# A contiguous, transposed copy of V for the weights-times-V products of the attention stage

### What does this kernel compute?

```python
q = (x @ wq.T).reshape(b, s, H, HD)      # H = 16, HD = 128; x is layer-normed
k = (x @ wk.T).reshape(b, s, H, HD)
v = (x @ wv.T).reshape(b, s, H, HD)
q = apply_rope(q, inv_freq)
k = apply_rope(k, inv_freq)
scores = jnp.einsum('bshd,bstd->bsht', q, k) / jnp.sqrt(jnp.float32(HD))
weights = jax.nn.softmax(scores, axis=-1)
attn = jnp.einsum('bsht,bstd->bshd', weights, v)
x = x + attn.reshape(b, s, HIDDEN) @ wo.T
x = x + ffn(layernorm(x))                # gate, up and down with uint8 weights
```

### Which lines change?

A new buffer `vre` holds V of the tile with t inside and d outside, contiguous. GpSimd fills it once for each tile, behind its 11 score products, with one copy that reads V with the step of 128 elements. All 16 second products, those of GpSimd and those of VectorE, read `vre` in place of `vt`. The buffer is single: the copy waits for the last second product of each engine of the tile before.

```diff
+        vre = sbc("vre", [128, 2048], BF16)
...
                 last_sc = max(M["prod_rd"])
                 M["sc_done"] = last_sc
+                M["vre_used"][bi] = M["vre_cp"] = em.do(
+                    "gpsimd", "tensor_copy", vre[:],
+                    bc_ap(vt[bi], 0, [[1, 128], [128, 16]]),
+                    waits=[("d_vr", M["vld"][bi]),
+                           ("gpsimd", M["atg_last"]),
+                           ("vector", M["atv_last"])])
...
                     pbc = bc_ap(pbf, hh * 16, [[0, 128], [1, 16]])
-                    vv = bc_ap(vt[bi], 0, [[1, 128], [128, 16]])
+                    vv = vre.ap().rearrange("p (d t) -> p d t", d=128)
                     pv = em.do(
                         peng, "tensor_tensor",
                         prod[pb].ap().rearrange("p (d t) -> p d t", d=128),
                         pbc, vv, ALU.mult,
                         waits=[("vector", pn), ("vector", M["prod_rd"][pb]),
-                               ("d_vr", M["vld"][bi])])
+                               ("gpsimd", M["vre_cp"])])
```

### Where does the old version spend its time?

The page is one execution under the profiler, slowest core; times in us unless marked ns, Lnnn a source line. Parts: engine busy times, 40 slices in busy tenths (PEclk is TensorE's granted clock), DMA queues, the critical chain, the costliest instruction groups (busy, mean ns, idle before and its releaser), DMA issues.

```text
span 7966.6 us, 47331 instructions; the slowest of 8 cores (7898.4 to 7966.6 us)
## 1 busy us (share of the span) xinstructions
PE 3958.5 (50%) x17408; PEld 1759.6 (22%) x17408; DVE 1890.9 (24%) x1216; ACT 1202.2 (15%) x1450; POOL 1825.7 (23%) x443
## 2 busy tenths in 40 slices
PE   0475757001111111111111499659976898669965
PEld 0232323000000000000000244224432343234422
DVE  2100000266556565556655000000000000000000
ACT  3321212001111111111111221002100121001100
POOL 0000000376556656665654000000000000000000
PEclk9987878555555555555555799879988899889987
DMA  6224242301111211111111566456644665466644
GB/s 151 89 78 102 85 100 82 68 25 45 57 50 52 65 45 45 45 45 45 45 57 42 136 153 140 87 127 154 153 97 91 166 152 121 90 148 153 143 85 111
DMA packets 1769860, 741.46 MB, mean 93 GB/s; under 512 B 1632336, under 2 KB 1689712, under 8 KB 1759392
## 3 DMA queue, kind: packets, MB, share of 16 engines
q1 hardware_dynamic: 1658048, 520.16, 29.0%
q10 hardware_dynamic: 99840, 167.80, 5.8%
q0 software_dynamic: 11744, 50.46, 3.3%
HBM read 604.10 MB, written 167.77 MB: 97 GB/s over the span
## 4 chain that ended last, share of the span: by engine, by line
PE 43%; DMA 20%; DVE 13%; POOL 10%; issue 8%; ACT 4%; ACTq 1%; SPq 0%; DVEq 0%; POOLq 0%
PE ps_dn L99 13%; PE ps_g L99 11%; PE ps_u L99 11%; POOL prod L90 10%; DMA wdb<-wd_sc 6%; PE ps_p L99 6%; DVE prod L90 5%; DVE sc_sb L90 4%; DMA wg_sc<-cvout 3%; DMA wu_sc<-cvout 2%; DVE red L90 2%; DMA wd_sc<-cvout 2%; PE ps_y L99 2%; DMA cvin<-gwT 1%; DMA wo_bf<-woT 1%
## 5 line engine op out<-in xcount | busy, mean ns | idle before, releaser
L99 PE MATMUL ps_y<-wo_bf,aTs 128*128 128x512 bf16 x1024 | 288.6, 452 | 2231.7 <-ACT yrow_t L90 1918.6
L99 PE MATMUL ps_dn<-h_sb,wdb 128*128 128x512 bf16 x4096 | 1024.2, 417 | 507.7 <-DMA wdb<-wd_sc 501.9
L90 POOL TENSOR_TENSOR prod<-qt,kt 128x2048 bf16<-128x2048 bf16 x176 | 856.5, 4903 | 675.7 <-DVE sc_sb L90 461.0
L90 POOL TENSOR_TENSOR prod<-pbf,vt 128x2048 bf16<-128x2048 bf16 x176 | 922.6, 5284 | 355.2 <-DVE pbf L90 355.2
L99 PE MATMUL ps_g<-xn2q,wgb 128*128 128x512 bf16 x4096 | 934.5, 382 | 128.5 <-DMA wgb<-wg_sc 128.5
L99 PE MATMUL ps_p<-wst,xnT 128*128 128x512 bf16 x3072 | 759.3, 413 | 355.6 <-ACT prow L90 228.6
L99 PE MATMUL ps_u<-xn2q,wub 128*128 128x512 bf16 x4096 | 925.8, 379 | 0.0
L90 DVE TENSOR_REDUCE sc_sb<-prod 128x16 f32<-128x2048 bf16 x256 | 578.3, 2283 | 1371.7 <-POOL prod L90 1363.2
L118 POOL DMA_DIRECT2D out_rows<-outt x16 | 8.6, 537 | 3636.0 <-DVE outt L90 3526.3
L90 DVE TENSOR_REDUCE red<-prod 128x128 f32<-128x2048 bf16 x256 | 585.2, 2286 | 570.0 <-POOL prod L90 561.8
L99 PEld LDWEIGHTS ps_dn<-h_sb,wdb 128*128 128x128 bf16 x4096 | 426.7, 105 | 1105.2 <-issue 712.5
(11 more groups left out here) (52 smaller groups left out, 923.1 us busy)
## 6 DMA issues: line engine op xcount, KB each, us to landing
wgb<-wg_sc SPq DMA_DIRECT2D x256, 512.0 KB, 5.3
wub<-wu_sc SPq DMA_DIRECT2D x256, 512.0 KB, 5.4
wdb<-wd_sc SPq DMA_DIRECT2D x128, 1024.0 KB, 7.6
wg_sc<-cvout ACTq DMA_DIRECT2D x128, 256.0 KB, 2.0
wu_sc<-cvout ACTq DMA_DIRECT2D x128, 256.0 KB, 2.3
wd_sc<-cvout ACTq DMA_DIRECT2D x128, 256.0 KB, 2.4
cvin<-gwT SPq DMA_DIRECT2D x128, 128.0 KB, 3.8
xrow<-x_own SPq DMA_DIRECT2D x8, 2048.0 KB, 11.7
```

Source lines behind the costliest of these rows:

```text
L90: ins = getattr(self.h, opname)(*args, **kw)
L99: ins = self.h.matmul(*args, **kw)
```

### What were the times without the change?

| what | value |
|---|---|
| time, two runs | 7968.26 and 8138.2 us |
| the profiled execution's own time | 7968.26 us |
| its span, slowest core (core 4) | 7966.6 us |
| TensorE matmul busy | 3958.5 us (50%) |
| VectorE busy | 1890.9 us (24%) |
| ScalarE busy | 1202.2 us (15%) |
| GpSimd busy | 1825.7 us (23%) |
| the attention stage, first to last product on GpSimd | 1500.7 to 4310.7 us |

### Did it help?

Change in run time: -5.2%.

The change makes the kernel faster. Its four comparable executions took 7551.25 to 7559.05 us; those of the kernel before took 7943.94 to 7968.26 us in four and 8026.73 us in a fifth. The ratio is 0.9479, with a 95% interval of 0.9433 to 0.9526; its mean of before counts the fifth, and without it the ratio is 0.950.

The account below looks back on a forecast made before the run. The bound was a serial attention round of 181.8 us for each of 16 token tiles, no engine full. 16 x (13.4 + 14.8 - 1.5) = 427 us off 7967 gave 7540 us, range 7450 to 7760.

Parts of the forecast that it names:

- the difference between score and V products: Attention stage: V products take 5.28 against 4.06 us on GpSimd, 3.587 against 1.215 on VectorE, because of V's step.
- GpSimd saves 13.4 us a round: GpSimd's 11 V products in the attention stage: each gets 1.22 us shorter, 13.4 us a round.
- VectorE's tail: VectorE's five V products and sums after GpSimd's: from 32.3 to 17.5 us, 14.8 saved a round, 237 in all.
- The next scores wait for ScalarE's work behind the last sum: Attention stage: ScalarE's cast, weight conversion and layer norm start after the last sum; the next scores wait for those.
- The copy is hidden: The copy runs in GpSimd's 22.1 us wait before the softmax ends; 1.5 us allowed for meeting VectorE's score products.
- GpSimd's four early score products: Attention stage: GpSimd's four early score products still end inside its 33.6 us wait.
- the feed-forward is untouched: The feed-forward behind the attention stage: the change does not touch it.
- The way to a slower kernel: Attention stage: both engines pay for rows of 16, and the copy holds VectorE up 5.3 us a round: 8052 us.

### Why was the prediction right?

The main cause of the gain of 5% is the step with which V was read. Read with 128 elements between neighbours, a product of 2048 elements took 5.28 us on GpSimd and 3.59 us on VectorE; with a step of one it takes 4.03 and 1.22. With V's own buffer read at step one, with no copy at all, the times were the same: 1.22 us for one product on VectorE, and 43.87 us for the 11 of GpSimd. In each tile GpSimd's 11 V products come first and VectorE's five behind them, on one serial round, so both savings shorten it: the attention stage fell from 2839.2 to 2446.7 us.

- That the difference between score and V products was the step and not the rows of 16 elements: right. With rows of 16 kept and the step put to one, both engines reached the speed of the score products. The reason given for it, that the sums over rows of 16 take only 2.29 us, could not show it, as 2.29 us is more than the 1.215 of a score product; a product over rows of 16 at step one, which took 1.22 us from V's own buffer, does.
- GpSimd saves 13.4 us a round: right. Its 11 products went from 57.67 to 43.87 us, 13.8 less. With GpSimd alone reading V with the step of 128 again, the stage was 223 us longer, which is 16 x 13.9.
- VectorE's tail, its five V products and sums behind GpSimd's last, falls by 14.8 us a round, from 32.3 to 17.5: the mechanism was right, the size was not, and this is the step that failed. It fell from 32.4 to 20.5 us, by 11.9. The forecast counted the last two products at 1.215 us, though the trace of before showed that they meet GpSimd's early score products (5.068 us against 3.587); they took 2.68. The difference of 1.46 us did not go away with the step. With GpSimd held back until VectorE was done, all five took 1.22 us. In the last tile nothing follows and all five took 1.22 us, but there the forecast's 5.068 us was wrong too: before, all five took 3.59, and the tail also fell by 11.9. The missing 2.9 us in 16 rounds are 46 us, of 237 forecast for this term. With VectorE alone reading with the step of 128 again the stage was 183 us longer.
- The next scores wait for ScalarE's work behind the last sum, so that the tail is on the round: right. From the end of the last sum to the start of GpSimd's run of seven score products it was 39.1 us before and 38.6 after, so what the tail lost the round lost.
- The copy is hidden and costs 1.5 us a round by lengthening a score product of VectorE: right, it was 1.2 us (2.42 against 1.215). The copy took 3.67 us and left 19.7 us of waiting behind it.
- GpSimd's four early score products still end inside its wait, and the feed-forward is untouched: right. 33.1 us of waiting are left behind the four. From the first gate matmul to the end it took 3434.8 to 3463.3 us on the 8 cores, and 3438.0 to 3460.7 before.

The measured terms make 16 x (13.8 + 11.9 - 1.2) = 392 us, against 392.5 measured in the stage and 427 forecast. That the time nevertheless came within 20 us of the 7540 forecast is owed in part to luck: the stage began 20 us earlier on the slowest core (1480.4 against 1500.7 us), in a part that the change does not touch and where the starts of single cores scatter by as much.

The way to a slower kernel, that rows of 16 were the cost and the copy would hold VectorE up by 5.3 us a round, did not come about: rows of 16 at step one took 1.22 us, and the copy cost 1.2.

### What carries over to other kernels?

An operand that several instructions read with a far step can be worth one strided copy in an engine's wait: here one copy of 3.67 us replaced 16 strided reads, and saved 1.25 us on each of GpSimd's and 2.4 on each of VectorE's. In a run that read V's own buffer with other steps it was nearly enough for GpSimd to have a step of 4 bf16 elements or less (45.27 us for its 11 products against 43.87), while VectorE needed a step of one (1.22 us against 2.28). Where the trace shows an instruction in two durations, find out which of them the change meets: here the lengthening by another engine's work stayed, 1.48 us before and 1.46 after, though the product itself had become faster.

### What did the runs show of the hardware?

- The step costs VectorE in two parts: one product took 1.22 us at step 1, 2.28 at 2 to 4, then up to 3.74 at 8, and between 3.57 and 3.85 from there to 128. The scatter beyond (3.81 at 16, 3.57 at 32, 3.85 at 120) was not explained.
- Rows of 16 that each start one element further, and so at odd elements too, cost almost nothing at step one: VectorE took 1.28 us against 1.22 for a product, and GpSimd 42.53 us against 43.87 for 11.
- Products of two SBUF operands on VectorE and GpSimd hold each other up: the two of VectorE that met GpSimd's run of four score products took 1.46 us longer each, and that run took 18.88 us against 16.08 alone, or 26.03 when VectorE's products had the step of 128. VectorE's sums kept 2.29 us beside GpSimd's products. The Trainium skill, SBUF — State Buffer, Who interferes with whom, says that a VectorE instruction with two SBUF inputs contends with a GpSimd instruction that reads SBUF and that a `tensor_reduce` does not; the trace agrees with both.
